# Attention stage of a graph layer: distances two tiles ahead, relu one tile ahead, one exponential for three heads, loops written out

## The diff under test

ScalarE's relu is issued one tile ahead, and one exponential of 3 x 512 elements takes the place of two; VectorE's distances are issued two tiles ahead of the products where they were one ahead; both engines' loops are written out, with constant addresses and constant semaphore values. The wait for the rows' maxima (`k_in`) moves into `distance`. The slots, the products' two buffers and TensorE's code are as they were.

```diff
 def exponentials_plain():
-    for c, (c0, w) in enumerate(CHUNKS):
-        def tile(t, k):
-            n = TILES * c
-            slot = (n + k) % SLOTS
-            place = wexp[:, slot, LAST, 0:w]
-            act.wait_ge(g_w, t + (n + 1))
-            nc.scalar.activation(place, row_of(c, LAST), ACT.Relu,
-                                 bias=h[:, bass.ds(t, 1), H + SCORES + LAST]).then_inc(g_relu, 1)
-            act.wait_ge(g_y, t + (n + 1))
-            both = wexp[:, slot, 0:LAST, 0:w]
-            nc.scalar.activation(both, both, ACT.Exp, bias=shift[:, 0:1], scale=-1.0)
-            act.wait_ge(g_relu, t + (n + 1))
-            nc.scalar.activation(place, place, ACT.Exp, bias=shift[:, 0:1], scale=-1.0).then_inc(g_e, 1)
...
-            tiles_by_four(act, 0, TILES, tile)
+    def distance(c, t):
+        w = CHUNKS[c][1]
+        n = TILES * c + t
+        if t == 0 and c < len(k_in):
+            act.wait_ge(k_in[c], 16)
+        act.wait_ge(g_w, n + 1)
+        nc.scalar.activation(wexp[:, n % SLOTS, LAST, 0:w], row_of(c, LAST), ACT.Relu,
+                             bias=h[:, t:t + 1, H + SCORES + LAST]).then_inc(g_relu, 1)
+    distance(0, 0)
+    for c, (c0, w) in enumerate(CHUNKS):
+        for t in range(TILES):
+            n = TILES * c + t
+            if t + 1 < TILES:
+                distance(c, t + 1)
+            elif c + 1 < NCH:
+                distance(c + 1, 0)
+            act.wait_ge(g_y, n + 1)
+            act.wait_ge(g_relu, n + 1)
+            place = wexp[:, n % SLOTS, :, 0:w]
+            nc.scalar.activation(place, place, ACT.Exp, bias=shift[:, 0:1], scale=-1.0).then_inc(g_e, 1)
+            if c == 0 and t == SLOT - 1:
+                keep_rows()
...
 def products_plain():
...
-    dve.wait_ge(k_in[0], 16)
-    distance(0, 0, 0)
+    distance(0, 0)
+    distance(0, 1)
     for c in range(NCH):
         for first, end, at in stretches(c):
             if c > 0 and first == SLOT:
                 keep(c - 1)
             dve.wait_ge(g_clear, 3 * c + min(first // SLOT, 2) + 1)
...
-            with dve.Fori(0, (end - first) // SLOTS) as p:
-                for k in range(SLOTS):
-                    distance(c, SLOTS * p + (first + k + 1), k + 1)
-                    product(c, SLOTS * p + (first + k), k, SLOTS * p + (at + k))
+            for t in range(first, end):
+                ahead = TILES * c + t + 2
+                if ahead < TILES * NCH:
+                    distance(ahead // TILES, ahead % TILES)
+                product(c, t, at + t - first)
     keep(NCH - 1)
```

More of the change, by code:

```diff
@@ L39 @@
 SLOTS = 4
+LAST = HEADS - 1
 ALPHA = 0.2
@@ L853, in level_sums_kept @@
                 keep_turned(3, len(GROUPS))
-            LAST = HEADS - 1
             def exponentials_signed():
@@ L1363, in products_plain, with distance, product @@
                 nc.vector.nop().then_inc(g_w, SLOTS)
[L1365 to L1372, removed]
-                    last.then_inc(g_y, 1)
[L1375 to L1381, removed]
+                def distance(c, t):
+                    w = CHUNKS[c][1]
+                    n = TILES * c + t
+                    if t == 0 and c < len(k_in):
+                        dve.wait_ge(k_in[c], 16)
+                    dve.wait_ge(g_w, n + 1)
+                    for i in range(LAST):
+                        last = nc.vector.tensor_scalar(wexp[:, n % SLOTS, i, 0:w], row_of(c, i),
+                                                       h[:, t:t + 1, H + i], 0.0, ALU.subtract, ALU.max)
+                    last.then_inc(g_y, 1)
+                def product(c, t, place):
+                    w = CHUNKS[c][1]
+                    n = TILES * c + t
+                    dve.wait_ge(g_e, n + 1)
+                    dve.wait_ge(g_mm, n + 1)
+                    nc.vector.tensor_tensor(wadj[:, n % 2, :, 0:w], wexp[:, n % SLOTS, :, 0:w],
+                                            ring[:, place:place + 1, 0:w].broadcast_to([128, HEADS, w]),
                                             ALU.mult).then_inc(g_w, 1)
-                dve.wait_ge(k_in[0], 16)
-                distance(0, 0, 0)
+                distance(0, 0)
+                distance(0, 1)
                 for c in range(NCH):
```

## The program it belongs to

```python
def _gat_head(h, node_adj, edge_adj, W, a):
    hW = h @ W
    hp = (node_adj > 0).astype(hW.dtype) @ hW
    hm = (node_adj < 0).astype(hW.dtype) @ hW
    e_plus = leaky_relu(concatenate([hp, hm], axis=1) @ a, ALPHA)[:, 0]
    e_minus = leaky_relu(concatenate([hm, hp], axis=1) @ a, ALPHA)[:, 0]
    att = where(edge_adj > 0, e_plus[None, :], NEG_INF)
    att = where(edge_adj < 0, e_minus[None, :], att)
    att = softmax(att, axis=1)
    return att * edge_adj @ hW
...
for i in range(1, HEADS):            # HEADS = 3
    edge_support = edge_support + _gat_head(h, node_adj_norm, edge_adj_norm, gat_W[i], gat_a[i])
```

## Baseline

| what | value |
|---|---|
| device time, median of 3 runs | 981.29 us (978.91 to 981.9) |
| the profiled execution's span | 1004.0 us |
| PE, DVE, ACT, POOL busy, whole span | 901.2, 694.9, 628.8, 148.5 us |
| attention matmuls (L1906), first to last start | 262.6 to 715.9 us |
| PE idle before these matmuls, whole stage | 13.2 us, 13.0 of it until DVE L1380 |
| DVE busy / ACT busy, 480 to 560 us | 79.05 / 72.61 of 80 us |
| granted PE clock, 380 to 740 us | 1.00 |

### Profiler output for the unedited kernel

One profiled execution on the slowest core, in us unless ns is written; L12 is line 12 of the kernel. 1 busy time (PEld: TensorE's weight loads), 2 busy tenths in 40 slices (PEclk: granted clock), 3 DMA queues, 4 the chain that ended last, 5 costly groups with the idle time before them and its releaser, 6 DMA issues.

```text
span 1004.0 us, 10398 instructions
## 1 busy us (share of the span) xinstructions
PE 901.2 (90%) x2770; PEld 458.4 (46%) x2770; DVE 694.9 (69%) x1287; ACT 628.8 (63%) x922; POOL 148.5 (15%) x184
## 2 busy tenths in 40 slices
PE   5999999899799999999999999999998771587787
PEld 5634343466674344444444444444544331376542
DVE  6523333352799899999999999999667785321234
ACT  2345554511799898998998989989433331564531
POOL 0000000000000000010000001010132555256540
PEclk9999999999899999999999999999999895699989
DMA  9877767220089956645445465220300021455523
GB/s 283 305 249 270 261 228 257 71 87 16 10 214 318 328 180 183 145 120 143 121 121 144 118 179 168 84 104 1 119 1 6 27 72 35 133 145 166 154 98 123
DMA packets 100635, 145.26 MB, mean 145 GB/s; under 512 B 11469, under 2 KB 51079, under 8 KB 99559
## 3 DMA queue, kind: packets, MB, share of 16 engines
q1 hardware_dynamic: 97318, 137.90, 45.5%
q0 software_dynamic: 3264, 6.74, 1.9%
HBM read 122.02 MB, written 22.60 MB: 144 GB/s over the span
## 4 chain that ended last, share of the span: by engine, by line
PE 46%; issue 24%; DVE 19%; ACT 4%; DVEq 3%; POOL 2%; another core or an unknown queue 1%; DMA 1%; SPq 0%; ACTq 0%; POOLq 0%
PE psum L1788 15%; DVE work L1371 9%; PE psum L1906 7%; PE psum L1872 4%; DVE big L1380 3%; PE psum L2093 3%; PE psum L2104 2%; PE psum L2063 2%; DVEq L1371 2%; PE psum L1944 1%; PE psum L1945 1%; PE psum L1771 1%; POOL sorted_dram L703 1%; PE psum L1949 1%; PE psum L1727 1%
## 5 line engine op out<-in xcount | busy, mean ns | idle before, releaser
L1906 PE MATMUL psum<-big,h 128*128 128x512 f32 (+1 forms) x1092 | 444.0, 568 | 13.2 <-DVE big L1380 13.0
L1906 PEld LDWEIGHTS psum<-big,h 128*128 128x128 f32 x1092 | 206.1, 191 | 250.2 <-issue 176.3
L1380 DVE TENSOR_TENSOR big<-work,big 128x1536 f32<-128x1536 f32 (+1 forms) x182 | 299.1, 1643 | 8.3 <-ACT work L886 2.5
L884 ACT ACTIVATE work<-work,shift 128x1024 f32<-128x1024 f32 (+1 forms) x182 | 198.3, 1089 | 42.2 <-DVE work L1371 38.9
L1788 PE MATMUL psum<-big,h 128*128 128x512 f32 x312 | 146.3, 611 | 0.0
L1371 DVE TENSOR_SCALAR work<-rows,h 128x512 f32<-128x512 f32 x312 | 137.1, 482 | 2.8 <-POOLq L678 2.8
L886 ACT ACTIVATE work<-work,shift 128x512 f32<-128x512 f32 (+1 forms) x182 | 123.4, 678 | 0.0
L657 POOL TENSOR_SCALAR_AFFINE_SELECT big<-big 128x128 f32<-128x128 f32 x50 | 25.2, 505 | 633.7 <-DMA big<-adj_cols_dram 631.5
L880 ACT ACTIVATE work<-rows,h 128x512 f32<-128x512 f32 x156 | 110.6, 709 | 0.0
L1788 PEld LDWEIGHTS psum<-big,h 128*128 128x128 f32 x312 | 56.6, 191 | 68.9 <-issue 68.4
L756 ACT ACTIVATE work<-big 128x2048 bf16<-128x2048 f32 (+1 forms) x42 | 75.0, 1786 | 11.9 <-POOLq L670 9.3
(11 more groups left out here) (296 smaller groups left out, 832.8 us busy)
## 6 DMA issues: line engine op xcount, KB each, us to landing
big<-adj_cols_dram SPq DMA_DIRECT2D x30, 2048.0 KB, 8.0
sorted_dram<-zeros SPq DMA_DIRECT2D x15, 910.0 KB, 14.3
big<-adj_cols_dram SPq DMA_DIRECT2D x9, 1024.0 KB, 7.3
big<-adj_cols_dram SPq DMA_DIRECT2D x6, 1536.0 KB, 6.5
rows<-experts_dram SPq DMA_DIRECT2D x29, 257.5 KB
rows<-stats_dram SPq DMA_DIRECT2D x1, 4608.0 KB, 27.2
rows<-stats_dram SPq DMA_DIRECT2D x1, 3840.0 KB, 20.4
rows<-sorted_dram SPq DMA_DIRECT2D x29, 130.0 KB
```

The costliest lines, as they stand in the source:

```text
L884: nc.scalar.activation(both, both, ACT.Exp, bias=shift[:, 0:1], scale=-1.0)
L1380: nc.vector.tensor_tensor(wadj[:, k % 2, :, 0:w], wexp[:, (n + k) % SLOTS, :, 0:w], ring[:, bass.ds(place, 1), 0:w].broadcast_to([128, HEA ...
L1906: done = nc.tensor.matmul(sums[i], h[:, t, 0:H], wadj[:, t % 2 if v == "plain" else 0, i, 0:w], start=t == 0, stop=t == TILES - 1)
```

## Expected

The prediction took TensorE and VectorE to share the attention loop's bound; about 5 us of TensorE's waits and about 2 us in the first chunk, 981.3 - 7, made about 974 us, range 964 to 985 us.

## Measured

New time over old: 0.9973, so close to no change.

The changed kernel takes 978.58 us (median of 20 runs, 976.03 to 981.12) against 981.00 us of the kernel before on the same chip (20 runs, 978.91 to 983.67): 2.4 us less, a ratio of 0.9973 with a 95% interval of 0.9965 to 0.9982. The forecast of 974 us had the right direction and nearly three times the size.

The account below looks back on a forecast made before the run.

Parts of the forecast that it names:

- TensorE and VectorE share the bound: Attention loop, 345 to 700 us: TensorE busy 347.9 of 355 us; VectorE 2.47 to 2.57 us a tile against about 2.57.
- the register instructions ahead of the products might hold VectorE at 2.57 us: VectorE's looped products: 168 register instructions of about 75 ns, 12.6 us in all; without them perhaps about 2.47 us a tile.
- about 5 of TensorE's 13.2 us of waits would go: Whole attention stage: about 5 of TensorE's 13.2 us idle go; the rest is keeping finished chunks and the start.
- the half-width first chunk would give about 2 us: First attention chunk, half-width, where fixed costs weigh most: it may give about 2 us more.
- ScalarE's shorter exponential hardly matters in the full chunks: Full chunks: one exponential of about 1.60 us replaces 1152 + 708 ns, 0.26 us less a tile, hardly on the path.
- running two tiles ahead only removes ScalarE's waits: Full chunks: ScalarE's 36.1 us of waits before exponentials are for distances; running two tiles ahead only removes those.
- The slower way, code that must be fetched: Straight-line code for 182 tiles: 0.05 us lost a tile costs 9 us, giving 990 us; slower by over 0.3%: 0.18.
- The other rival in the forecast: Attention loop: TensorE's rate alone rules and time stays near 980 us; chance of within 0.3%: 0.20.

## Afterwards

### Why the prediction was right in direction and wrong in size

**The main cause: TensorE's matmuls pace the full chunks in both kernels, at 2.57 us a tile, and most of what TensorE waits for is not VectorE's tile rate.** The change shortens ScalarE's work and takes register instructions out of VectorE's stream, and a tile waits for neither: 978.58 us against 981.00, a ratio of 0.9973.

- *That TensorE and VectorE share the bound* was half right. Both were busy for 98% of the stage, and VectorE's tiles came every 2.47 to 2.57 us. With every sixth matmul left out and VectorE's work unchanged, a tile fell from 2.57 to 2.46 us in the kernel before as in the kernel after, so TensorE sets the pace, and VectorE alone could go 0.11 us a tile faster. The Trainium skill's "Perfetto Trace Analysis", under "Identifying the Most-Contended Engine", has the engine with the highest occupancy improved first, and judges TensorE not by its matmuls' busy share but by MFU (the share of its peak rate) and by the busy share of its weight loads. In the stage the weight loads were busy for 46% and VectorE for 98%, which points to VectorE; the runs decide otherwise.
- *That the register instructions ahead of the products might hold VectorE at 2.57 us* was wrong. With TensorE's pace taken away the loop with them runs at 2.46 us a tile, the same as written out. In the tiles of 2.57 us the product must then have waited for TensorE to free one of its two buffers; that is inferred, for waits of 0.1 us don't show as idle time.
- *That about 5 of TensorE's 13.2 us of waits would go* is the step that failed, and it carried the sum (981.3 us less 5 and 2 made the forecast of 974). They went from 13.0 to 12.8 us. With fifteen DMA fills (zeros for the buffer of sorted rows) issued later in both kernels, so that neither a stop for a load nor a late clear stands among them, they went from 10.4 to 9.6 us. They are nine single stops, not spread over the tiles. Five come from the three multiplications that scale each finished chunk, one behind the other; the change shortens each of these only from 1.12 to 1.15 us to 1.02 or 1.03, as here in the fourth chunk (TensorE's timeline before, then after):

```profile
464.50 5.85 PE L1906 MATMUL psum<-big,h 128*128 128x512 f32 x13 [1.15 <-DVE big L1380]
```
```profile
465.95 5.42 PE L1899 MATMUL psum<-big,h 128*128 128x512 f32 x12 [1.02 <-DVE big L1382]
```

With the multiplications put apart in the changed kernel these five stops went, the waits fell to 8.2 us and the time to a ratio of 0.9936. Another stop is for an adjacency load in the second chunk: 2.2 and 2.4 us in the two traces of the kernel before, 1.8 us after, none with the fills later. The rest stands at the stage's first tile (3.3 us after) and in the second chunk, at its first tile (2.4 us after, 1.0 to 1.4 us in the traces without a late clear or a pause) and behind the scaling of the first chunk (0.2 us).
- *That the half-width first chunk would give about 2 us* was too much, and what it gave was taken back. Its length fell from 40.5 us to 40.1 us with VectorE's half of the change alone (distances two tiles ahead, loop written out) and to 39.7 us with ScalarE's half alone (relu a tile ahead, one exponential). Then VectorE stood longer at the second chunk's load, 4.2 and 3.7 us instead of 2.8 and 2.9, because the load lands no earlier: the product of the tile behind it starts 85.0 us after the stage's first product in both traces of the kernel before and with ScalarE's half, and 85.6 us with VectorE's. The DMA engines are full there (share 1.05 to 1.10 from 332 to 348 us).
- *That ScalarE's shorter exponential hardly matters in the full chunks* was right: 1576 ns were measured for the estimated 1600, and ScalarE's half alone gave a ratio of 0.9991, with 1 inside its interval. That running two tiles ahead only removes ScalarE's waits was not: from 345 to 700 us those for distances fell from 33.2 to 11.9 us, but its waits in all rose from 36.1 to 45.9 us, as it now waits for VectorE's products too. It costs nothing, since ScalarE doesn't set the pace.
- *The slower way, code that must be fetched*, didn't come: VectorE's waits in the attention stage are for GpSimd, TensorE and ScalarE, the product's for nothing named being 0.5 us. The other rival in the forecast, that TensorE's rate alone rules and the time stays near 980 us, came nearest.

What the 2.4 us are is only partly shown. They come with VectorE's half of the change (0.9968 alone, 0.9951 to 0.9984; ScalarE's half 0.9991, 0.9977 to 1.0005). Chunks 2 to 5, counted from 0, are shorter by 0.7 us in all in each of the four traces with it that leave the matmuls and the scaling as they were, and 0.5 us of that are the shorter stops at the scaling. The first chunk is shorter by 0.3 to 0.6 us where no clear was late, but the load takes that back: the first two chunks together take 112.7 us with VectorE's half against 110.5 and 112.2 us in the two traces of the kernel before, and only with the fills later is a gain left, 107.2 against 107.8 us. The other 1.7 us or so are not located: single executions of the changed kernel differ by 5 us (976.03 to 981.12), and in the traces a stretch that the change doesn't touch, the last sums before the attention stage, ends (start of its last matmul) anywhere between 208.3 and 211.9 us. There the granted clock from 192 to 200 us was 1.00 in the traces that end at 208.3 and 208.7 us, and 0.64 and 0.62 in those that end at 211.6 and 211.9 us. Whether writing the loop out or the second tile of lead brought the gain wasn't tried.

### What to carry to other kernels

Where two engines are both busy to 98%, find the pace before shortening either: take a sixth of one engine's work away and see whether the period moves, or look at how fast the follower runs when it catches up after a stop (2.46 us here, in the trace of before already). Then split the pacing engine's waits by what stands at each: here nine waits made up 12.8 us. Spreading out a burst of 1.9 us in the follower, once a chunk, brought 3.6 us more by the ratios, and clearing the way of one load in a full DMA stretch took the kernel before to 0.9951, against 0.9973 for everything done to the tile's own code. What the chunk ahead of that load gained, the load took back.

### What the runs showed of the hardware

In the one trace of the kernel after, GpSimd's four clears of adjacency tiles for the second chunk took 7.31 us where the trace before has 2.29. VectorE, which needs them, then stopped for 1.3 us, and TensorE was busy for 1.60 of 4 us and came back with a granted clock of 0.58 (stretch, us, busy time of PE, PEld, DVE, ACT and POOL with their instructions, granted clock, DMA share, GB/s):

```profile
302.00:306.00 4.00, 1.60 (x5) 0.68 (x4) 4.00 (x6) 3.38 (x4) 0.00 (x0) 0.99 0.93 299
306.00:310.00 4.00, 4.00 (x7) 1.62 (x6) 2.75 (x4) 3.25 (x3) 0.00 (x0) 0.58 1.03 433
310.00:314.00 4.00, 4.00 (x11) 1.80 (x10) 3.72 (x6) 2.62 (x3) 0.00 (x0) 1.00 0.97 397
```

A mean of 0.58 is mostly the lower of the two levels, 1.2 GHz; two tiles took 3.80 and 2.83 us instead of 2.57, 1.5 us in all. The Trainium skill's "SBUF — State Buffer", section "Who interferes with whom", says that a VectorE instruction with two inputs in SBUF contends with a GpSimd instruction that reads SBUF, and that beside a VectorE instruction in a two-port mode whoever issues first has the shared ports for the whole instruction while the other is blocked. The products have two inputs in SBUF and the clears read it, so the one stretched set of clears would fit (7.31 us), though no run shows that the ports were the cause; nine other traces, at 2.2 to 3.1 us with the same operations on VectorE, show that it needn't come to that.

Not every stop costs clock. At the second chunk's load VectorE stopped for 2.8 us in the first trace of the kernel before, TensorE stood still for 2.21 us, the granted clock stayed at 1.00 from 348 to 352 us and no tile behind it took over 2.7 us. In the second trace VectorE stopped for 2.9 us and TensorE for 2.35 us, the granted clock was 0.61 in the same window and two tiles took 3.71 and 2.98 us. This alone moves a single run by 1.5 us.
